# Self stage: the four key blocks of a unit that were not split are split too, by VectorE, from an exponential in PSUM

**Profile.** One profiled execution on the slowest core, in us unless ns is written; L12 is line 12 of the kernel. 1 busy time (PEld: TensorE's weight loads), 2 busy tenths in 40 slices (PEclk: granted clock), 3 DMA queues, 4 the chain that ended last, 5 costly groups with the idle time before them and its releaser, 6 DMA issues.

```text
span 4899.9 us, 77804 instructions
## 1 busy us (share of the span) xinstructions
PE 4393.3 (90%) x21728; PEld 3098.1 (63%) x21728; DVE 2603.7 (53%) x6354; ACT 2343.3 (48%) x4022; POOL 1597.2 (33%) x1720
## 2 busy tenths in 40 slices
PE   2899999899978999999968989998999699999898
PEld 1788666566645666656648876665666466666665
DVE  3456677467744453536336556774775453636362
ACT  0556577577722323232226647774777123223232
POOL 0333588488810000000004328883887000000000
PEclk7999999999999999999979999999999899999999
DMA  4422010000033142323143310000000432323222
GB/s 155 96 53 43 21 24 11 10 23 18 8 97 98 42 102 53 84 58 78 37 158 73 79 24 23 18 8 17 18 18 12 129 84 54 83 50 83 69 61 78
DMA packets 156540, 275.97 MB, mean 56 GB/s; under 512 B 20772, under 2 KB 129282, under 8 KB 149706
## 3 DMA queue, kind: packets, MB, share of 16 engines
q1 hardware_dynamic: 156130, 271.01, 21.4%
HBM read 87.91 MB, written 37.66 MB: 26 GB/s over the span
## 4 chain that ended last, share of the span: by engine, by line
PE 75%; issue 7%; DVE 6%; ACT 4%; DMA 3%; POOL 3%; SPq 1%; DVEq 1%; POOLq 0%; ACTq 0%
PE SC L798 38%; PE TP L798 17%; PE OV L798 14%; PE TP L900 3%; POOL QS L1699 2%; DVE cmax L1544 2%; ACT Pb L1252 2%; ACT PHI L1257 2%; DVE cmax L1589 1%; DMA QM<-qone_d 1%; DMA KB<-tvx_d 1%; DVE un L1533 1%; PE TP L1103 1%; PE TP L1032 0%; PE SC L1032 0%
## 5 line engine op out<-in xcount | busy, mean ns | idle before, releaser
L1699 POOL TENSOR_TENSOR QS<-Pb,PHI 128x384 fp32r<-128x384 f32 x1344 | 1318.8, 1010 | 442.3 <-ACT PHI L1257 442.2
L1252 ACT ACTIVATE Pb<-SC 128x768 f32<-128x768 f32 x864 | 701.5, 812 | 324.3 <-PE SC L798 309.9
L1283 ACT ACTIVATE Pb<-SC 128x768 f32<-128x768 f32 (+1 forms) x528 | 412.1, 782 | 820.2 <-PE SC L798 819.0
L1647 POOL TENSOR_SCALAR Wg<-Wg 128x512 f32<-128x512 f32 x16 | 23.9, 1492 | 2140.9 <-DVEq L442 1894.4
L798 PE MATMUL SC<-XN,Wg 128*128 128x384 f32 x1536 | 518.0, 500 | 80.3 <-issue 40.8
L1257 ACT ACTIVATE PHI<-SC 128x768 fp32r<-128x768 f32 (+1 forms) x864 | 573.7, 664 | 0.0
L1544 DVE TENSOR_REDUCE cmax<-SC 128x1 f32<-128x512 f32 x732 | 459.4, 628 | 119.5 <-PE SC L798 119.3
L1544 DVE TENSOR_REDUCE cmax<-TP 128x1 f32<-128x512 f32 x708 | 449.5, 635 | 114.2 <-PE TP L798 113.7
L798 PE MATMUL SC<-QS,KST 128*128 128x384 f32 x1728 | 507.2, 375 | 1.8 <-DVE QS L1526 1.8
L798 PEld LDWEIGHTS SC<-XN,Wg 128*128 128x128 f32 x1536 | 300.0, 196 | 290.7 <-issue 99.1
L798 PE MATMUL SC<-KST,QS 96*128 96x512 f32 (+3 forms) x1020 | 434.9, 431 | 42.8 <-DVE cmax L1544 24.7
(11 more groups left out here) (156 smaller groups left out, 7455.4 us busy)
## 6 DMA issues: line engine op xcount, KB each, us to landing
QM<-QHc SPq DMA_DIRECT2D x96, 288.0 KB, 3.3
QB<-QLc SPq DMA_DIRECT2D x96, 288.0 KB, 3.7
res<-res_d SPq DMA_DIRECT2D x96, 192.0 KB, 2.3
KB<-KA SPq DMA_DIRECT2D x96, 192.0 KB, 3.5
QA<-QHc SPq DMA_DIRECT2D x192, 96.0 KB, 3.3
KST<-KH SPq DMA_DIRECT2D x48, 288.0 KB, 4.2
QB<-anx_d SPq DMA_DIRECT2D x96, 144.0 KB, 5.7
Wg<-in_wgrp SPq DMA_DIRECT2D x17, 768.0 KB, 5.1
```

Source lines behind the costliest of these rows:

```text
L1252: nc.scalar.activation(dst.rearrange("p (k n) -> p k n", k=2), ST[:, n % 2, :, 0:CH], ACT.Exp).then_inc(f_ex, 1)
L1283: nc.scalar.activation(Pb[:, o:o + w * CH].rearrange("p (k n) -> p k n", k=w), ST[:, n % 2, 0:w, 0:CH], ACT.Exp).then_inc(c_ex, 1)
L1647: nc.gpsimd.tensor_scalar(q, q, scale, None, ALU.mult).then_inc(s_ws, 1)
L1699: nc.gpsimd.tensor_tensor(PLO[:, n % 3, k * CH:(k + 1) * CH], Pb[:, o:o + CH], PHI[:, n % 3, k * CH:(k + 1) * CH].bitcast(F32), ALU.subtract)\
```

**Timings so far.**

| what | us |
|---|---|
| median of 3 runs | 4908.06 (4907.07 to 4908.17) |
| profiled execution, its own time / its span | 4901.73 / 4899.9 |
| a stretch of 320 us within one self stage: PE / DVE / ACT / POOL busy | 311.29 / 222.44 / 255.32 / 278.94 |
| granted TensorE clock in that stretch, share of full speed | 1.00 |
| one unit: start of `un` (L1533) at 1007.73 and at 1023.49 | 15.76 |
| exponential of 768 columns (L1252; L1257), of 384 (L1257), mean | 0.81; 0.81, 0.49 |
| start of L1257 after the start of L1252 in a pair | 0.71 |
| copy of a unit's sum (L1244), 384 columns | 0.48 |
| subtraction on GpSimd (L1699), 384 columns | 1.01 |
| VectorE 512 columns, one operand in PSUM, one in SBUF (L1470) | 0.69 |

**Computes.**

```
def self_attention(qkv_self):           # B = 2, N = 48*48 = 2304, 8 heads of 32
    ...
    scores = jnp.einsum('bhnd,bhmd->bhnm', q * scale, k)
    a = jax.nn.softmax(scores, axis=-1)
    out = jnp.einsum('bhnm,bhmd->bhnd', a, v)
```

**Change tried.**

`SPLIT` is now called `BY_POOL` and tells which blocks GpSimd subtracts; the other four of a unit are subtracted by VectorE. In an odd pair ScalarE now takes the exponential of the first block into `Pb`, of both blocks into `PHI`, waits for that (`f_ph`), and takes that of the second block once more, in place in `ST`. VectorE subtracts `PHI` from it (`low`), one pair later, behind the first item of that step. The scores that write this `ST` buffer next wait for the subtraction (`f_ld`) in place of ScalarE. The values product of these blocks becomes two fp32r matmuls.

```diff
-                    pe.wait_ge(f_eh, u0 * PAIRS + (CREDIT + n - 1))
+                    if n >= 2 and not BY_POOL[(n - 2) % PAIRS][1]:
+                        pe.wait_ge(f_ld, u0 * LOWS_DVE + ((n - 2) // PAIRS * LOWS_DVE + DVE_AT[(n - 2) % PAIRS, 1] + 1))
+                    else:
+                        pe.wait_ge(f_eh, u0 * PAIRS + (CREDIT + n - 1))
...
-                    if SPLIT[p][k]:
+                    if BY_POOL[p][k]:
                         pe.wait_ge(f_lp, u0 * LOWS + (u * LOWS + LOW_AT[p, k] + 1))
-                        mm(OU[u % 2], VX[:, t, j, :], PHI[:, n % 3, part], start=(t == 0), stop=False)
-                        last = mm(OU[u % 2], VX[:, t, j, :], PLO[:, n % 3, part],
-                                  start=False, stop=(t == NT - 1))
                     else:
-                        pe.wait_ge(f_ex, u0 * PAIRS + (n + 1))
-                        o = (n % 3) * 2 * CH + k * CH
-                        last = mm(OU[u % 2], VX[:, t, j, :].bitcast(F32), Pb[:, o:o + CH],
-                                  start=(t == 0), stop=(t == NT - 1))
+                        pe.wait_ge(f_ld, u0 * LOWS_DVE + (u * LOWS_DVE + DVE_AT[p, k] + 1))
+                    mm(OU[u % 2], VX[:, t, j, :], PHI[:, n % 3, part], start=(t == 0), stop=False)
+                    last = mm(OU[u % 2], VX[:, t, j, :], PLO[:, n % 3, part], start=False, stop=(t == NT - 1))
...
-                    dst = Pb[:, (n % 3) * 2 * CH:(n % 3 + 1) * 2 * CH]
-                    nc.scalar.activation(dst.rearrange("p (k n) -> p k n", k=2), ST[:, n % 2, :, 0:CH],
-                                         ACT.Exp).then_inc(f_ex, 1)
-                    w = sum(SPLIT[n % PAIRS])
-                    dst = PHI[:, n % 3, 0:w * CH]
-                    nc.scalar.activation(dst.rearrange("p (k n) -> p k n", k=w), ST[:, n % 2, 0:w, 0:CH],
-                                         ACT.Exp).then_inc(f_eh, 1)
+                    w = sum(BY_POOL[n % PAIRS])
+                    dst = Pb[:, (n % 3) * 2 * CH:(n % 3) * 2 * CH + w * CH]
+                    nc.scalar.activation(dst.rearrange("p (k n) -> p k n", k=w), ST[:, n % 2, 0:w, 0:CH], ACT.Exp)
+                    ins = nc.scalar.activation(PHI[:, n % 3, :].rearrange("p (k n) -> p k n", k=2),
+                                               ST[:, n % 2, :, 0:CH], ACT.Exp)
+                    if w == 1:
+                        ins.then_inc(f_ph, 1)
+                        act.wait_ge(f_ph, gi * (UNITS * LOWS_DVE) + (
+                            n // PAIRS * LOWS_DVE + DVE_AT[n % PAIRS, 1] + 1))
+                        ins = nc.scalar.activation(ST[:, n % 2, 1, 0:CH], ST[:, n % 2, 1, 0:CH], ACT.Exp)
+                    ins.then_inc(f_eh, 1)
...
+                def low(n):
+                    dve.wait_ge(f_eh, u0 * PAIRS + (CREDIT + n + 1))
+                    nc.vector.tensor_tensor(PLO[:, n % 3, CH:2 * CH], ST[:, n % 2, 1, 0:CH],
+                                            PHI[:, n % 3, CH:2 * CH].bitcast(F32), ALU.subtract).then_inc(f_ld, 1)
                 for n in range(UNITS * PAIRS):
-                    for it in beside(n // PAIRS, n % PAIRS):
+                    items = beside(n // PAIRS, n % PAIRS)
+                    for it in items[:1]:
+                        item(*it)
+                    if n and not BY_POOL[(n - 1) % PAIRS][1]:
+                        low(n - 1)
+                    for it in items[1:]:
                         item(*it)
```

More of the change, by code:

```diff
@@ L103 @@
 PAIRS = NT // 2
-SPLIT = [[True, p % 2 == 0] for p in range(PAIRS)]
-LOWS = sum(map(sum, SPLIT))
-LOW_AT = {}
+BY_POOL = [[True, p % 2 == 0] for p in range(PAIRS)]
+LOWS = sum(map(sum, BY_POOL))
+LOWS_DVE = 2 * PAIRS - LOWS
+LOW_AT, DVE_AT = {}, {}
 for _p in range(PAIRS):
     for _k in range(2):
-        if SPLIT[_p][_k]:
-            LOW_AT[_p, _k] = len(LOW_AT)
+        _at = LOW_AT if BY_POOL[_p][_k] else DVE_AT
+        _at[_p, _k] = len(_at)
 VW = 2 * D0 + 1
@@ L396, in build @@
         f_st = sem("f_st")
-        f_ex = sem("f_ex")
         f_eh = sem("f_eh")
         f_lp = sem("f_lp")
+        f_ld = sem("f_ld")
+        f_ph = sem("f_ph")
         f_pv = sem("f_pv")
@@ L1696, in selfa @@
                     hold(pool, f_eh, n0 + (CREDIT + n + 1))
-                    for k in range(sum(SPLIT[n % PAIRS])):
+                    for k in range(sum(BY_POOL[n % PAIRS])):
                         o = (n % 3) * 2 * CH + k * CH
```

**Outcome.** Slower: a run takes 0.56% more time than it did.

| | before | changed |
|---|---|---|
| median, us (measured side by side, 5 runs each) | 4907.07 (4902.35 to 4908.17) | 4932.02 (4928.36 to 4938.81) |
| ratio, 95% interval | 1 | 1.0056 [1.0042, 1.0070] |
| profiled execution, its own time / its span, us | 4901.73 / 4899.9 | 4932.02 / 4930.2 |

The changed kernel is slower by 0.56% by the ratio, some 27 us; the medians alone differ by 25. The first view is the busy time of each engine of the changed kernel in the stretch that the table of before has (columns: the stretch and its length; PE, PEld, DVE, ACT and POOL busy, with instructions; granted clock; DMA share; GB/s).

A forecast was written before the change was run, and what follows sets the result against it. TensorE was taken to set the pace in the self stage, 15.76 us a unit, 96 units. 15.76 - 1.1 + 1.4 - 0.55 = 15.5 us a unit, 25 us off the kernel: 4882 us, range 4815 to 4955.

The forecast's parts named there:

- TensorE sets the pace, and four blocks a unit give back 1.1 us, 108 us in all: In the self stage's values product, four blocks a unit each shorten from 0.64 to 0.36 us; at most 108 us.
- New stalls of 1.4 us, of which 0.55 overlap old ones, net 0.85 us a unit: In four steps a unit, scores waiting for VectorE's subtraction add 0.5 + 0.5 + 0.1 + 0.3 us; about 0.55 overlaps.
- The 1.05 us of old waits: Waits that a unit was said to have already, 1.05 us, with which about 0.55 us of new stalls should overlap.
- Scores wait for the subtraction behind a maximum, such a step lasts 2.0 us: Scores of pair n+1 wait for pair n-1's subtraction on VectorE: at least 2.0 us, against TensorE's own work of about 1.5.
- The two steps that begin with a row copy: Two of the four steps with a subtraction, where VectorE begins with a shorter row copy: 0.1 and 0.3 us of stall.
- ScalarE stays under the period: ScalarE's odd pairs gain a third exponential; its unit rises to some 14.4 us, under the old period but near it.
- The strongest way to the other side: VectorE, held for ScalarE's third exponential, delays maxima; no stalls overlap: 16.5 us a unit, about 4980 us; slower given 0.35.

The follow-up runs named there:

- TensorE's part alone: The changed kernel without the third exponential and VectorE's subtraction, the four blocks' rest not computed, scores waiting for ScalarE alone: 4863.17 us, ratio 0.9905.

**Why the prediction pointed the wrong way.**

The forecast was 4882 us, 25 us faster; the kernel became 27 us slower. The main cause of the slower kernel is the new wait that ties the score buffer to VectorE: with VectorE's 0.55 us operation kept, but reading SBUF so that the next scores wait for ScalarE alone, the kernel took 4874.9 us (0.9944 of before); with the wait it took 4932.0 (1.0056). By these ratios the hold is worth 55 us, the time of VectorE itself nothing clear of the noise. The forecast had put a price on this hold, and its sum for the added work came out near. What turned the sign is the gain that was set against it: 1.1 us a unit, of which 0.48 came.

Point by point:

- **TensorE sets the pace, and four blocks a unit give back 1.1 us, 108 us in all: this term failed.** The blocks did become 0.28 us shorter: TensorE's busy time fell by 1.1 us a unit. But with TensorE's part alone, without the added exponential and subtraction, the kernel took 4863.2 us, 0.95% below before by the ratio: 47 us (42 by the medians), or 0.48 us a unit by the steps. The four pairs that multiply such a block lost 1.07 us together; two others gained 0.60: pair 4, which waits for VectorE's maxima behind the output of the last unit, and pair 8, in which the product waits for GpSimd. TensorE was 97% busy, but its matmuls' waits for these two engines grew from 8.5 to 21.1 us in 320, about 0.6 us a unit, which is the part of the 1.1 us that did not come. A high busy share was read as "every microsecond taken off comes back", and it didn't.
- **New stalls of 1.4 us, of which 0.55 overlap old ones, net 0.85 us a unit: near in sum, in part by luck.** From TensorE's part alone to the changed kernel a unit went from 15.30 to 16.09 us, 0.79. Of it 0.19 came with ScalarE's third exponential, for which the forecast had no term, and 0.62 with the hold on the scores; VectorE's operation alone changed it by -0.02. The four steps with a subtraction gained 1.0 us together and not 1.4, and the others lost 0.2 and not 0.55: the two errors cancel. The 1.05 us of old waits that the forecast counted on is in none of its rows; TensorE's idle time before the change was 8.7 us in 320, 0.43 us a unit.
- **Scores wait for the subtraction behind a maximum, such a step lasts 2.0 us: right for pair 2, too short for pair 4.** Pair 2 took 2.10 us, pair 4 took 2.67: there the subtraction stands behind the output of the unit before and two maxima, not one, since the output item makes VectorE late. With TensorE's part alone pair 4 took 2.18 us already, where the forecast had TensorE's own work of 1.5. The two steps that begin with a row copy were given 0.1 and 0.3 us of stall: against TensorE's part alone one went from 1.64 to 1.69 us, the other from 1.84 to 1.74.
- **ScalarE stays under the period: right, but its extra work still cost.** It was busy 283 of 320 us, 14.2 us a unit, where 14.4 had been named. Giving the third exponential back to TensorE's part alone took the kernel from 0.9905 to 0.9942 of before, some 18 us; in it TensorE's weight loads wait 42.1 us in 320 for GpSimd, which subtracts behind ScalarE, where they waited 32.7.
- **The strongest way to the other side** was VectorE held for ScalarE, maxima late behind it, and no overlap with old stalls, 4980 us. (Its sum is 16.56 us a unit, written as 16.5.) The sign came out so, but not by that mechanism: in the changed kernel VectorE stood idle 1.2 us in 320 ahead of its subtractions. Only with the subtraction moved ahead of the items does this hold show (VectorE stood 24.4 us in 320 for ScalarE), and that kernel took 4944.2 us.

In numbers of a unit: the forecast was 15.76 - 1.1 + 0.85 = 15.5 us; the runs say 15.78 - 0.48 + 0.79 = 16.09. The added side came near; the gain was taken at full price where less than half of it came. The runs add the parts in one order, TensorE's first; another order could divide the difference otherwise.

What stays open: which of the waits for the maxima and for GpSimd would have to go for the rest of the 1.1 us to come back. No run took either away.

**What to carry to other kernels.**

An engine that is 97% busy in a ring of four engines may still be waiting in its turn: price a saving on it by the steps in which it waits, since shortening the other steps lets the old waits grow (here 47 us came of 108). When work moves to another engine, ask first which buffer it keeps occupied: 0.55 us on VectorE, four times a unit, cost nothing measurable while no score buffer hung on it, and 55 us when the next scores had to wait for it in a queue with other users. Moving the operation forward in that queue only moved the wait here: the scores waited less for VectorE, the maxima came later, and the kernel was no faster.

**What the runs showed of the hardware.**

VectorE's subtraction of 384 columns took 540 to 559 ns in all 384 executions with one operand in PSUM (the changed kernel). With both operands in SBUF (the changed kernel with ScalarE's third exponential written to SBUF) it took 537 to 1241 (median 601), and GpSimd's subtractions rose from 1011 to 1059 ns in the mean; those of VectorE that ran while GpSimd was idle took 0.54 to 0.55 us. A maximum of one SBUF operand, put in the place of the subtraction, took 546 ns in the mean, with GpSimd's at 1013. The forecast for the kernel with the third exponential in SBUF had counted only the wait that it took away, and not this. The Trainium skill, page "SBUF — State Buffer", section "Who interferes with whom", says that a VectorE instruction with two SBUF inputs contends with a GpSimd instruction that reads SBUF, and that one with at most one SBUF input, outside the two-port performance modes, does not. The traces agree with it in all three forms: 540 to 559 ns with one operand in PSUM, 546 with the one SBUF operand, up to 1241 with both.
